# Two heads' score and context products issued alternately in a fused two-layer graph kernel

### What does this kernel compute?

```python
h = relu(layernorm(x))                                   # layer 0
q, k, v = (heads(h @ W + b) for W, b in qkv)             # 6 heads of 64
probs = softmax(q @ k.T / 8 + where(adj, 0, -9e15))      # 256 x 256 for each graph and head
x = x + (probs @ v) @ Wf + bf
h = relu(layernorm(x))                                   # layer 1
f = h @ W1                                               # 12 heads of 32
a = leaky_relu(src(tanh(f)) + dst(tanh(f)).T, 0.2)
f = elu(softmax(where(adj, a, -999)) @ f + b)
gate = sigmoid(h @ Hw.T + Hb)
x = x + gate * f + (1 - gate) * h
```

### What was edited?

Units are taken two at a time, the two heads (sides) that share a chunk of qT and kT. Scores of both heads are issued in every even step: first one mask product over a whole bank for each head (512 columns instead of two of 256), then the four score products, alternating between the lower 64 and the upper 64 partitions. Contexts of both heads are issued in odd steps, alternating between the two halves of the result rows. VectorE takes both maxima in the even step and one reciprocal for both heads in the odd one; ScalarE takes four exponentials in the even step, both normalisations in the odd one, and copies both transposes in the next even one. Layer 0 gets a fourth bank (0, 1, 2, 4), in two sets of two; layer 1 rotates over 5 to 7, and all row broadcasts use bank 5. `probsT` has four buffers instead of three. The split of the context into high and low parts moves from steps 7, 11 and the end to steps 6, 10 and 14, on VectorE to a place right behind the maxima. All four output tiles start before the last gather of the steps.

```diff
-CONTEXT = (7, 11)
-LATER = (4, 8)
+HEADS2 = UNITS // 2
+CONTEXT = (6, 10, 14)
...
-    layer0 = [(x, n % 3) for n, x in enumerate(layer0)]
+    layer0 = [(x, four[n % 4]) for n, x in enumerate(layer0)]
+    for i in range(HEADS2 + 1):
+        layer0 += [(("S", 2 * i + k), four[2 * (i % 2) + k]) for k in range(2) if i < HEADS2]
+        layer0 += [(("PT", 2 * i - 2 + k), four[2 * ((i - 1) % 2) + k]) for k in range(2) if i > 0]
+    layer0 += [(("D", t), four[t]) for t in range(T)]
...
-    layer1 = [(x, 4 + n % 4) for n, x in enumerate(layer1)]
-    layer1 += [(("SR", n), 4 + (n + 1) % 2) for n in range(UNITS)]
+    layer1 = [(x, 5 + n % 3) for n, x in enumerate(layer1)]
+    layer1 += [(("SR", n), 5) for n in range(UNITS)]
...
-        def scores(n):
+        def scores(i):
...
+            for side in range(2):
+                nc.tensor.matmul(o[side][:, :], ident_b[:, :], mask[:, 2 * g:2 * g + 2, :].rearrange("p t k -> p (t k)"),
+                                 start=True, stop=False, skip_group_check=True)
...
             for q in range(2):
-                t = 2 * g + q
-                o_q = o[:, q * NODES:(q + 1) * NODES]
-                nc.tensor.matmul(o_q, qT[rows, c, seg(t)], kT[rows, c, g * NODES:(g + 1) * NODES], start=True, stop=False)
-                last = nc.tensor.matmul(o_q, ident_b[:, :], mask[:, t, :], start=False, stop=True)
-            last.then_inc(use0.sem, 1)
+                for side in range(2):
+                    rows = slice(side * HD, (side + 1) * HD)
+                    last = nc.tensor.matmul(o[side][:, q * NODES:(q + 1) * NODES], qT[rows, c, seg(2 * g + q)],
+                                            kT[rows, c, g * NODES:(g + 1) * NODES], start=False, stop=True,
+                                            skip_group_check=True)
+                    if q == 1:
+                        last.then_inc(use0.sem, 1)
...
             for k in range(2):
-                last = nc.tensor.matmul(ctx[side * HD:(side + 1) * HD, g * NODES:(g + 1) * NODES],
-                                        v_sb[:, 2 * g + k, head * HD:(head + 1) * HD], probsT[:, n % 3, k, :],
-                                        start=k == 0, stop=k == 1)
+                for side in range(2):
+                    head = 2 * c + side
+                    last = nc.tensor.matmul(ctx[side * HD:(side + 1) * HD, g * NODES:(g + 1) * NODES],
+                                            v_sb[:, 2 * g + k, head * HD:(head + 1) * HD],
+                                            probsT[:, (2 * i + side) % 4, k, :], start=k == 0, stop=k == 1,
+                                            skip_group_check=True)
             last.then_inc(pv_done.sem, 1)
...
-            if p0 is not None and s < UNITS:
-                scores(s)
+            if p0 is not None and s % 2 == 0 and s // 2 < HEADS2:
+                scores(s // 2)
...
-            if p0 is not None and 0 <= s - 2 < UNITS:
+            if p0 is not None and s % 2 == 0 and 0 < s // 2 <= HEADS2:
                 probs_T(s - 2)
+                probs_T(s - 1)
...
-            if p0 is not None and 0 <= s - 3 < UNITS and s - 3 not in LATER:
-                if s - 4 in LATER:
-                    context(s - 4)
-                context(s - 3)
+            if p0 is not None and s % 2 == 1 and 0 <= s - 3 < UNITS:
+                context((s - 3) // 2)
...
+            if p0 is not None and s % 2 == 0 and s < UNITS:
+                for n in (s, s + 1):
+                    dve.wait_ge(use0.sem, use0.upto(p0, filled("S", n)))
+                    o = bank_of("S", n)
+                    nc.vector.tensor_reduce(nmax[:, n % 4, :], o[:, :].rearrange("p (q k) -> p q k", q=2),
+                                            AX.X, ALU.max, negate=True).then_inc(max_done.sem, 1)
+            if p0 is not None and s in CONTEXT:
+                context_low(CONTEXT.index(s))
+            if p0 is not None and s % 2 == 1 and s < UNITS:
+                i = s // 2
+                two = slice((s - 1) % 4, (s - 1) % 4 + 2)
+                dve.wait_ge(exp_done.sem, exp_done.upto(p0, 4 * i + 4))
+                nc.vector.reciprocal(rinv[:, two, :], rsum[:, two, :]).then_inc(rinv_done.sem, 1)
+                dve.wait_ge(rinv_done.sem, rinv_done.upto(p0, i + 1))
+                for n in (s - 1, s):
+                    nc.vector.tensor_scalar(probs[:, n % 4, 1, :], probs[:, n % 4, 1, :], rinv[:, n % 4, 1:2], None,
+                                            ALU.mult).then_inc(pn1_done.sem, 1)
```

More of the change, by code:

```diff
@@ L118, in _banks @@
 def _banks():
+    four = (0, 1, 2, 4)
     layer0 = [("A", c) for c in range(KC)] + PROJECTIONS + [("E", c) for c in range(KC)]
-    for s in range(UNITS + 2):
-        layer0 += [("S", s)] * (s < UNITS) + [("PT", s - 2)] * (s >= 2)
-    layer0 += [("D", t) for t in range(T)]
-    layer0 = [(x, n % 3) for n, x in enumerate(layer0)]
+    layer0 = [(x, four[n % 4]) for n, x in enumerate(layer0)]
[3 more added lines that the diff above has]
+    layer0 += [(("D", t), four[t]) for t in range(T)]
     layer1 = []
@@ L179, in graph_layers @@
     probs = sb("probs", [P, 4, 2, NODES])
-    probsT = sb("probsT", [P, 3, 2, NODES])
+    probsT = sb("probsT", [P, 4, 2, NODES])
     nmax, rsum, rinv = sb("nmax", [P, 4, 2]), sb("rsum", [P, 4, 2]), sb("rinv", [P, 4, 2])
@@ L236, in graph_layers @@
     q_done, k_done, v_done = sig("q_done", KC), sig("k_done", KC), sig("v_done", T)
-    max_done, exp_done, rinv_done = sig("max_done", UNITS), sig("exp_done", 2 * UNITS), sig("rinv_done", UNITS)
+    max_done, exp_done, rinv_done = sig("max_done", UNITS), sig("exp_done", 2 * UNITS), sig("rinv_done", HEADS2)
     pn0_done, pn1_done = sig("pn0_done", UNITS), sig("pn1_done", UNITS)
-    pt_done, pv_done = sig("pt_done", UNITS), sig("pv_done", UNITS)
+    pt_done, pv_done = sig("pt_done", UNITS), sig("pv_done", HEADS2)
     chi_done, clo_done, y_done = sig("chi_done", KC), sig("clo_done", KC), sig("y_done", T)
@@ L351, in s_rows @@
             g, head = gat(n)
+            o = bank_of("SR", n)
             if used_before(p, "SR", n):
                 pe.wait_ge(*reader_done(p, "SR", n))
-            o = bank_of("SR", n)
             for k in range(2):
@@ L389, in gather @@
             last.then_inc(mm_done.sem, 1)
-        def scores(n):
[L393 to L398, removed]
+        def scores(i):
+            c, g = i // 2, i % 2
+            o = [bank_of("S", 2 * i + side) for side in range(2)]
+            for side in range(2):
+                if used_before(p0, "S", 2 * i + side):
+                    pe.wait_ge(*reader_done(p0, "S", 2 * i + side))
+            if i == 0:
+                pe.wait_ge(mask_done.sem, mask_done.upto(p0, 1))
+            for side in range(2):
+                nc.tensor.matmul(o[side][:, :], ident_b[:, :], mask[:, 2 * g:2 * g + 2, :].rearrange("p t k -> p (t k)"),
+                                 start=True, stop=False, skip_group_check=True)
+            if i == 0:
                 pe.wait_ge(q_done.sem, q_done.upto(p0, KC))
                 pe.wait_ge(k_done.sem, k_done.upto(p0, KC))
-                pe.wait_ge(mask_done.sem, mask_done.upto(p0, 1))
             for q in range(2):
-                t = 2 * g + q
-                o_q = o[:, q * NODES:(q + 1) * NODES]
-                nc.tensor.matmul(o_q, qT[rows, c, seg(t)], kT[rows, c, g * NODES:(g + 1) * NODES], start=True, stop=False)
-                last = nc.tensor.matmul(o_q, ident_b[:, :], mask[:, t, :], start=False, stop=True)
-            last.then_inc(use0.sem, 1)
+                for side in range(2):
[5 more added lines that the diff above has]
+                        last.then_inc(use0.sem, 1)
         def probs_T(n):
@@ L419, in probs_T, with context @@
             last.then_inc(use0.sem, 1)
[L421 to L425, removed]
+        def context(i):
+            c, g = i // 2, i % 2
+            pe.wait_ge(pt_done.sem, pt_done.upto(p0, 2 * i + 2))
+            if i == 0:
                 pe.wait_ge(v_done.sem, v_done.upto(p0, T))
-            if n == 0 and due(p0 - 1, KC):
+            if i == 0 and due(p0 - 1, KC):
                 pe.wait_ge(clo_done.sem, clo_done.upto(p0 - 1, KC))
-            if n % 4 == 0 and c > 0:
+            if g == 0 and c > 0:
                 pe.wait_ge(clo_done.sem, clo_done.upto(p0, c))
             for k in range(2):
-                last = nc.tensor.matmul(ctx[side * HD:(side + 1) * HD, g * NODES:(g + 1) * NODES],
-                                        v_sb[:, 2 * g + k, head * HD:(head + 1) * HD], probsT[:, n % 3, k, :],
-                                        start=k == 0, stop=k == 1)
+                for side in range(2):
+                    head = 2 * c + side
[3 more added lines that the diff above has]
+                                            skip_group_check=True)
             last.then_inc(pv_done.sem, 1)
@@ L528, in tensor_body @@
             pe.wait_ge(clo_done.sem, clo_done.upto(p0, KC - 1))
-            for t in range(3):
```

(44 more changed lines are left out.)

### What did one profiled run look like?

The page is one execution under the profiler, slowest core; times in us unless marked ns, Lnnn a source line. Parts: engine busy times, 40 slices in busy tenths (PEclk is TensorE's granted clock), DMA queues, the critical chain, the costliest instruction groups (busy, mean ns, idle before and its releaser), DMA issues.

```text
span 1851.8 us, 35395 instructions
## 1 busy us (share of the span) xinstructions
PE 1643.0 (89%) x12064; PEld 1213.1 (66%) x12064; DVE 1251.6 (68%) x3112; ACT 932.2 (50%) x2183; POOL 731.1 (39%) x813
## 2 busy tenths in 40 slices
PE   5998999899898998999999899998999899899734
PEld 4575857668586675857667585775857667585634
DVE  3446857668586766857677685766858668675857
ACT  3655454545546455453555546355553645546231
POOL 4123525335243353524335243443615335243344
PEclk9997979979799998979989898997979979898967
DMA  4000100001000010100001000010100001000000
GB/s 137 1 23 1 41 0 22 21 1 40 0 20 20 0 40 0 40 0 19 20 0 40 0 28 11 0 40 0 40 0 20 20 0 40 0 9 12 1 17 18
DMA packets 37645, 34.28 MB, mean 19 GB/s; under 512 B 18400, under 2 KB 37600, under 8 KB 37600
## 3 DMA queue, kind: packets, MB, share of 16 engines
q1 hardware_dynamic: 37600, 33.71, 6.0%
HBM read 21.12 MB, written 12.58 MB: 18 GB/s over the span
## 4 chain that ended last, share of the span: by engine, by line
issue 40%; PE 30%; POOL 16%; DVE 11%; ACT 1%; DMA 1%; POOLq 0%; SPq 0%; DVEq 0%; ACTq 0%
PE bank L405 7%; PE bank L336 5%; PE bank L338 4%; PE bank L337 4%; POOL part L936 3%; POOL hy L991 2%; PE bank L432 2%; POOL X L1000 2%; PE bank L406 2%; POOL G L1008 2%; POOL xb L971 2%; DVE h L625 2%; PE bank L387 2%; PE bank L417 2%; DVE Mp L577 2%
## 5 line engine op out<-in xcount | busy, mean ns | idle before, releaser
L577 DVE SCALAR_TENSOR_TENSOR Mp<-bank,d_neg,adj_n 128x256 bf16<-128x256 f32 x768 | 315.5, 474 | 30.9 <-PE bank L356 30.7
L405 PE MATMUL bank<-kT,qT 64*128 64x256 f32 x768 | 306.3, 483 | 19.1 <-DVE hT_lo L687 19.1
L701 DVE TENSOR_REDUCE nmax<-bank 128x2 f32<-128x512 f32 x192 | 132.2, 688 | 218.9 <-PE bank L406 218.7
L865 ACT ACTIVATE probs<-bank,nmax 128x256 f32<-128x256 f32 x384 | 178.1, 470 | 194.1 <-DVE nmax L701 194.0
L432 PE MATMUL bank<-probsT,v_sb 128*64 128x256 f32 x768 | 205.5, 464 | 51.9 <-DVE hT_lo L635 51.9
L1000 POOL TENSOR_TENSOR X<-G,X 128x792 bf16<-128x792 f32 x64 | 109.3, 1708 | 337.2 <-ACT X L896 337.2
L387 PEld LDWEIGHTS bank<-X,Mp 128*128 128x128 bf16 x4608 | 173.1, 103 | 42.4 <-issue 32.3
L405 PEld LDWEIGHTS bank<-kT,qT 64*128 64x128 f32 x768 | 128.4, 209 | 110.1 <-issue 62.4
L387 PE MATMUL bank<-X,Mp 128*128 128x66 bf16 x4608 | 190.2, 202 | 7.0 <-DVE Mp L577 7.0
L417 PE MATMUL bank<-ident,probs 128*128 128x128 f32 x768 | 147.0, 325 | 51.7 <-ACT probs L865 50.9
L432 PEld LDWEIGHTS bank<-probsT,v_sb 128*64 128x64 f32 x768 | 88.4, 159 | 124.3 <-issue 105.9
(11 more groups left out here) (142 smaller groups left out, 3929.9 us busy)
## 6 DMA issues: line engine op xcount, KB each, us to landing
x_sb<-in_x SPq DMA_DIRECT2D x16, 768.0 KB, 4.7
out<-hy SPq DMA_DIRECT2D x32, 384.0 KB, 2.4
adj_u<-in_adj SPq DMA_DIRECT2D x16, 128.0 KB, 4.5
adjT_u<-in_adjT SPq DMA_DIRECT2D x16, 128.0 KB, 2.5
y<-in_Wq SPq DMA_DIRECT2D x1, 576.0 KB, 6.0
hr<-in_Wk SPq DMA_DIRECT2D x1, 576.0 KB, 9.9
hy<-in_Wv SPq DMA_DIRECT2D x1, 576.0 KB, 9.9
gl<-in_Wf SPq DMA_DIRECT2D x1, 576.0 KB, 10.8
```

The lines of the kernel that those rows point to most:

```text
L405: nc.tensor.matmul(o_q, qT[rows, c, seg(t)], kT[rows, c, g * NODES:(g + 1) * NODES], start=True, stop=False)
L577: last = nc.vector.scalar_tensor_tensor(Mp[:, n % 2, k, j, :], o[:, k * NODES:(k + 1) * NODES], d_neg[:, t, head + k:head + k + 1], adj_n[ ...
L701: nc.vector.tensor_reduce(nmax[:, s % 4, :], o[:, :].rearrange("p (q k) -> p q k", q=2), AX.X, ALU.max, negate=True).then_inc(max_done.sem, 1)
L865: nc.scalar.activation(probs[:, s % 4, q, :], o[:, q * NODES:(q + 1) * NODES], ACT.Exp, bias=nmax[:, s % 4, q:q + 1], accum_out=rsum[:, s ...
```

### How long did it take before?

| | |
|---|---|
| time, median of 3 runs | 1828.19 us (1824.29 to 1832.67) |
| span of the profiled execution | 1851.8 us |
| TensorE matmul busy | 1643.0 us, 89% |
| VectorE busy | 1251.6 us, 68% |
| ScalarE busy | 932.2 us, 50% |
| GpSimd busy | 731.1 us, 39% |
| mean granted TensorE clock | 0.902 |

### What was expected?

Limits taken: TensorE, and the steps' middle set by layer-1 factors. Of 9.4 us behind it, about 6 taken back and 0.3 for the bank leave about 3.2 a pair, times 16: 51 off 1828, so 1777 us, between 1705 and 1845.

### Did it help?

The kernel now needs 0.7% more time.

The kernel after takes 1842.15 us (median of 14 runs, 1834.73 to 1848.69) beside 1830.41 us of the kernel before in the same job: ratio 1.007, 95% interval 1.005 to 1.0089. It is slower by 0.7%. The profiled execution has a span of 1839.6 us.

A forecast was written before the change was run, and what follows sets the result against it.

The forecast's parts named there:

- Products on different halves of the array overlap: TensorE, steps: row halves overlap like column halves; two heads' scores about 1.8 us, two contexts about 1.2, 220 us in all.
- Most of that is not on the path: Units up to 7: TensorE already waits 3.15 us for normalised probabilities, a point set by layer-1 factors; nothing counted.
- The single bank may cost 0.3 us a pair: Row broadcasts, all in one bank: may cost a further 0.3 us a pair.
- the 9.4 us gained behind the middle: Behind unit 7: scores about 3 us, contexts 3, a 3.37 us wait; about 6 taken back by chain, copy order, lower clock.
- The wait for the low part of the context: TensorE, behind the middle: this 3.37 us wait goes, since the copy is taken a step ahead of its use.
- The strongest way to the other side: Two-head chain and single bank: about 2 us more on each pair, 1860 us; slower had chance 0.18.

### Why was the prediction wrong?

The forecast was faster, 1777 us; measured was slower by 0.7%, 1842 us beside 1830. The main cause is the bank that the change took from the row broadcasts. All twelve broadcasts of a pair now go through one bank, so each can start only when VectorE has finished the four operations (1.65 us) on the one before, and VectorE in turn stands until the next broadcast is written (38.6 us in all; 3.8 in the changed kernel with two banks, 30.7 in the kernel before). TensorE waits 125.3 us there; in the kernel before no wait there is put down to VectorE. With two banks given back, by putting both gather accumulators into one bank and no longer keeping their sums apart, the changed kernel took 1734.63 us, 5.3% less than the kernel before and about 110 us less than with one bank; and the kernel before with this part of the change alone took 3.2% more, 1898.08 us. That 1842 us still lies in the stated range, up to 1845, is no credit to the forecast: its direction was wrong.

- *Products on different halves of the array overlap, some 220 us of TensorE's time.* Right: its recorded busy time fell from 1643.0 to 1407.6 us, two heads' contexts took the 1.08 us of one (1.2 forecast), and two heads' masks and scores 1.67 us (1.8 forecast).
- *Most of that is not on the path, since the middle of the steps is fixed by the layer-1 factors.* Right in kind. The first half of the steps (from the first scores to ScalarE's first copy of the factors' products) lost 7.7 us of TensorE work and became 2.7 us shorter. With GpSimd's reduction over partitions, which feeds the factors, replaced by a copy, the kernel before fell by 6.2% and the changed one to the same time (1714.84 and 1715.52 us): that chain holds both. About half of what the changed kernel's TensorE waits for ScalarE's copies in front of the contexts comes from it too: 188.0 us with the reduction and 95.2 without. Counting nothing there was a little low.
- *The single bank may cost 0.3 us a pair.* This is the step that failed: 110 us over 16 pairs are 6.9 us. In the pair cut into stretches the rest of the change made the pair 6.4 us shorter (109.2 to 102.8 us) and the bank made it 6.6 us longer again (109.4). The prediction gave no row for the 0.3 us; what it left out is what VectorE does between one broadcast and the next. Behind the output products it does three residual sums (1.48 us) and then the four operations on a broadcast (1.65 us), and the next broadcast, which used to go ahead in the other bank, now stands 2.07 us; in the first slots 1.53 us; in the second half of the steps the waits of 0.6 to 2.0 us stand in a stretch in which TensorE's clock is already low (0.72 after, 0.77 before).
- *Of the 9.4 us gained behind the middle the longer two-head chain takes back about 6.* Only the net was measured, and it was somewhat too dark: with the bank given back the second half of the steps became 4.3 us shorter (37.1 to 32.9), and all stretches of a pair together 6.4 us, where about 3.5 had been forecast ahead of the bank's term. The wait for the low part of the context, 51.9 us in all before, is gone, as forecast. Without the bank loss the forecast of faster would have held (1734.63 us).
- *The strongest way to the other side: longer chain and single bank put 2 us on each pair.* The net was 0.7 us a pair, and the bank made it: with the bank given back the longer chain left a gain. Putting ScalarE's copies ahead of the exponentials, which shortens the chain from scores to context, cut TensorE's wait for the copies from 188.0 to 107.9 us and left the time where it was: 1.0106 of the kernel before (1.0048 to 1.0164) beside 1.007.

The Trainium skill's TensorEngine Tiling (Array Packing), PSUM Bottleneck, says that tiling speeds up TensorE but not the emptying of PSUM. The trace agrees: TensorE's recorded work fell by 235 us, while VectorE's row maxima of the scores took 132.2 us before and 123.4 after, and ScalarE's exponentials 178.1 and 176.7. The Trainium skill's TensorEngine Tiling (Array Packing), Gotcha 1: PSUM Pressure, says that different row tiles write to different banks. The change follows it: the two heads' scores go to two banks, and layer 0 takes a fourth; no run here put both into one. The Trainium skill's PSUM — Partial Sum Buffer, in the section on bank collisions, says to guard PSUM by bank and quadrant, not by address; by that rule the two halves of the broadcast bank could not be refilled one by one. No run here shows it.

What stays open: whether banks can be laid out so that both the two-head steps and two broadcast banks fit with correct accumulators. The freed bank came from an accumulator, and no layout that computes the reference was tried. How the 5.3% divides among overlapping products, one mask product per bank, layer 0's fourth bank and the earlier split of the context was not tried either.

### What carries over to other kernels?

Count the banks that a change takes from others as closely as the work that it saves: a producer and a consumer that shared two buffers and now share one stop overlapping, and that cost 3.2% here alone and 6.0% in the faster kernel. Size such a term from what the consumer does, in its order, between one buffer and the next (here 1.48 and 1.65 us in a row), not from its busy share. And when an engine waits in two places, shortening one may only lengthen the other; give each wait its own run, and follow it past the engine that it is named after: half of the wait for ScalarE's copies went when the reduction on GpSimd was left out.

### What was not expected of the hardware?

A reduction over partitions on GpSimd, of 128 x 24 values and 0.43 us in the records, once for each of the 16 pairs, cost the kernel before 6.2% (1714.84 us with a copy within each partition in its place, ratio 0.9376), about 7 us each time. In the kernel after the records show 6.3 us from its input (the maximum ends at 790.2 us) to its end at 796.5, and another 6.8 us until GpSimd's next operation:

```profile
789.98 0.18 DVE L726 TENSOR_TENSOR dmax<-sd 128x24 f32<-128x24 f32 x1
```

```profile
796.10 0.43 POOL L998 PARTITION_ALL_REDUCE dmax<-dmax  x1 [8.08 <-issue]
803.34 0.82 POOL L1011 TENSOR_TENSOR G<-h,e_leak 128x384 f32<-128x384 f32 x1 [6.82 <-issue]
```

The factors that this operation needs were there at 798.26 us (797.94 + 0.32 on ScalarE), so for 5.1 of those 6.8 us GpSimd stands with its inputs ready and no event in the trace that it waits for. With the copy in place of the reduction, the same operation waits for those factors instead, 81.2 us in 16 times. What GpSimd does in that time no run shows.
